# Selecting and gathering routed tokens inside the last attention step, with heavy products among the light units

## The edit

The selection becomes part of the scheduled order of the last step: the products for ties, slots and row numbers use the same ring of accumulators as the maxima, and the flag tiles and the gathers are items of the vector engine's and GpSimd's lists. The flag tiles now use two buffers of 8 tiles, in memory of the attention's front. The pacing constants change. In the tail, the heavy block's parts stand between the light units; a unit's attention rows are loaded once its transposes are done, ahead of the store of its output; the adds of the first four row groups are issued before the last light unit's work on GpSimd.

```diff
-STEP, PACE = 27.53, 31.86
-SOON, LATER, BEHIND = 0.19, 11.5, 1.84
+STEP, PACE = 29.60, 29.94
+SOON, LATER, BEHIND = 0.15, 8.0, 1.44
...
-        ("Vector", "KEY"): [("KEY",)],
+        ("Tensor", "SEL"): [("TIES",), ("SLOTS",)] + [("N", b) for b in range(4)],
+        ("Vector", "KEY"): [("KEY",), ("TIES",), ("SLOTS",)],
+        ("Vector", "HOT"): [("HOT", k) for k in range(16)],
+        ("Vector", "N"): [("N", b) for b in range(4)],
+        ("Pool", "G"): [("G", b) for b in range(4)],
...
-        return 12.09 * PACE
+        return 12.88 * PACE
...
+        if engine == "Tensor" and kind in ("TIES", "SLOTS", "N"):
+            return STEP * (STEPS - 1)
+        if kind == "HOT":
+            return STEP * (STEPS - 0.5) + x[1]
...
             def unit(i, u, more=True):
 
+                if more:
+                    sp.wait_ge(saT_ps, 8 * i + 4 * u + 4)
+                    load_sa(i + 1, u)
                 sp.wait_ge(ob_done, 8 * i + 4 * u + 4)
                 sp.dma_start(ob3[bass.ds(2 * i + u, 1)].rearrange("a p t e -> (a p) t e"), ob[:, u]).then_inc(out_st[u], 16)
                 if more:
-
-                    sp.wait_ge(saT_ps, 8 * i + 4 * u + 4)
-                    load_c(i + 1, u)
+                    load_x(i + 1, u)
...
+                elif kind == "N":
+                    b = item[1]
+                    pe.wait_ge(hot_done, 8 * (b + 1))
+                    for hh in range(2):
+                        for k in range(8):
+                            mm = pe.matmul(psM[:, s, 2 * hh:2 * hh + 2], hot[b % 2][:, k, hh * P:(hh + 1) * P],
+                                           tokid[:, :, 8 * b + k], start=(k == 0), stop=(k == 7))
...
+            transposes_c(0, 0, 0)
+            unit(0, 0)
+            unit(0, 1)
+            gathered(0)
+            heavy_hidden(0, range(4))
+            unit(1, 0)
+            heavy_hidden(0, range(4, NHC))
+            unit(1, 1)
+            heavy_out(0, range(2))
+            unit(2, 0)
+            heavy_out(0, range(2, 4))
+            unit(2, 1)
+            gathered(1)
+            heavy_hidden(1, range(4))
+            unit(3, 0)
+            heavy_hidden(1, range(4, NHC))
+            unit(3, 1, more=False)
+            heavy_out(1, range(4))
...
             gathered_stats(0)
-            unit(B - 1, 1, range(2))
+            unit(0, 0)
             gathered_invert(0)
-            unit(B - 1, 1, range(2, 4))
+            gathered_stats(1)
+            unit(0, 1, range(2))
             gathered_normalise(0)
-            gathered_stats(1)
+            unit(0, 1, range(2, 4))
             gathered_invert(1)
+            unit(1, 0)
             gathered_normalise(1)
...
+            gathered_gates()
+            unit(1, 1)
...
+            heavy_rows(range(2))
+            unit(2, 0)
+            heavy_rows(range(2, 4))
+            unit(2, 1)
+            unit(3, 0)
+            unit(3, 1)
+            heavy_rows(range(4, NSLOT))
...
+            def gather(b):
+
+                if b == 0:
+                    for u in range(2):
+                        pool.wait_ge(pieces_st[u], 64 * (NQ // 2))
+                s, at = place["N", b]
+                pool.wait_ge(free[s], at + 1)
+                for st in (2 * b, 2 * b + 1):
+                    pool.indirect_dma_start(out=xg[:, st, :], out_offset=None, in_=xf,
+                                            in_offset=bass.IndirectOffsetOnAxis(ap=idx[:, st:st + 1], axis=0)).then_inc(g_in[st], 16)
...
             gathered_factors(0)
-            gather(1)
+            unit(1, 0)
             gathered_factors(1)
...
+            unit(1, 1)
+            unit(2, 0)
+            unit(2, 1)
+            unit(3, 0)
+            add_rows(range(4))
+            unit(3, 1)
+            add_rows(range(4, NSLOT))
```

More of the change, by code:

```diff
@@ L176, in ready @@
                               done.get(("landed", ("LV", q))), last if kb == 0 else 0.0)
+            if kind == "TIES":
+                return latest(slot_free(), after(("Vector", ("KEY",))))
+            if kind == "SLOTS":
+                return latest(slot_free(), after(("Vector", ("TIES",))))
+            if kind == "N":
+                return latest(slot_free(), after(("Vector", ("HOT", 4 * x[1] + 3))))
             return slot_free()
         if engine == "Vector":
+            if kind == "HOT":
+                return after(("Vector", ("SLOTS",)) if x[1] < 8 else ("Tensor", ("N", x[1] // 4 - 2)))
             if kind == "KEY":
@@ L214, in ready @@
                 return after(("Pool", ("S", ROUNDS - 1)), ("Pool", ("RA", N_ITERS - 1)))
+            if kind == "G":
+                return after(("Vector", ("N", x[1])))
             if kind == "CX":
@@ L795, in _ @@
                         sp.wait_ge(sa_st[u], 64 * 2)
-                        load_c(0, u)
+                        load_sa(0, u)
+                        load_x(0, u)
                 elif item[0] == "BULK":
@@ L911, in unit, with gathered @@
                         hidden(i if u == 0 else i + 1, 1 - u)
[L913 to L923, removed]
+            def gathered(h):
                 for t in range(4):
@@ L926, in _, with heavy_hidden @@
                     act.wait_ge(gT_ps, st + 1)
-                    nc.scalar.activation(xgT[:, :, st * P:(st + 1) * P], psX[:, st % 2, 0:KE * P].rearrange(
+                    nc.scalar.activation(xgT[:, :, st * P:(st + 1) * P], psG[:, st % 2, 0:KE * P].rearrange(
                         "p (k n) -> p k n", k=KE), ACT.Copy).then_inc(gT_done, 1)
-                for c in range(NHC):
+            def heavy_hidden(h, cs):
+                for c in cs:
                     m = NHC * h + c
@@ L980, in _, with prefix @@
             tile_a(0, 1)
+            def prefix(out_, flags):
+                pe.matmul(out_, earlier[:, :], flags, start=True, stop=False)
+                o, f = (y.rearrange("p (b k) -> p b k", k=8) for y in (out_, flags))
+                for d in range(1, 8):
+                    mm = pe.matmul(o[:, :, d:8], ones[:, :], f[:, :, 0:8 - d], start=False, stop=(d == 7))
+                return mm
             def ring_item(item):
@@ L1007, in ring_item @@
                                        start=(k == 0), stop=(k == KE - 1))
+                elif kind == "TIES":
+                    pe.wait_ge(sl, 7)
+                    pe.wait_ge(consts, N_CONST)
+                    pe.matmul(psM[:, s, 0:2 * NT], ones[:, :], above[:, :, :].rearrange("p w n -> p (w n)"), start=True, stop=True)
+                    mm = prefix(psM[:, s, 2 * NT:3 * NT], above[:, 1, :])
+                elif kind == "SLOTS":
+                    so, to = place["TIES",]
+                    pe.wait_ge(free[so], to + 1)
+                    mm = prefix(psM[:, s, 0:NT], chosen[:, :])
+                elif kind == "N":
[5 more added lines that the diff above has]
+                                           tokid[:, :, 8 * b + k], start=(k == 0), stop=(k == 7))
                 else:
@@ L1101, in project_c, with unit @@
                 mm.then_inc(o_ps, 1)
-            def unit(i, u, more=True, numbers=False):
+            def unit(i, u, more=True):
                 for t in range(4):
-                    if numbers and t == 2:
-                        number_slots()
                     if t < 3:
@@ L1153, in _, with heavy_hidden @@
                     pe.wait_ge(gn_done, st + 1)
-                    if st >= 2:
+                    if t >= 2:
                         pe.wait_ge(gT_done, st - 1)
+                    elif h > 0:
+                        pe.wait_ge(hh_done, NHC * h)
                     elif st == 0:
-                        pe.wait_ge(saT_done, NT)
+                        pe.wait_ge(ot_done, 2 * NQ)
                     for k in range(KE):
-                        mm = pe.transpose(psX[:, st % 2, k * P:(k + 1) * P], xgn[:, st, k * P:(k + 1) * P], ident[:, :])
+                        mm = pe.transpose(psG[:, st % 2, k * P:(k + 1) * P], xgn[st][:, k * P:(k + 1) * P], ident[:, :])
                     mm.then_inc(gT_ps, 1)
+            def heavy_hidden(h, cs):
                 pe.wait_ge(gT_done, 4 * h + 4)
-                for c in range(NHC):
+                for c in cs:
                     m = NHC * h + c
-                    if m >= 2:
+                    if c >= 2:
                         pe.wait_ge(hh_done, m - 1)
-                    elif m == 0:
-                        pe.wait_ge(ot_done, 2 * NQ)
                     for k in range(KE):
@@ L1172, in _, with heavy_out @@
                     mm.then_inc(hh_ps, 1)
-                for t in range(4):
+            def heavy_out(h, ts):
+                for t in ts:
                     st = 4 * h + t
[L1175 to L1180, removed]
+                    o = psH[:, st % 2, 0:E]
+                    if st >= 2:
+                        pe.wait_ge(hv_half, st - 1)
                     for c in range(NHC):
@@ L1363, in keys, with choose @@
```

(147 more changed lines are left out.)

33 lines of the change are left out of this document (17 added, 16 removed).

## The program it belongs to

```python
xn = layernorm(x)
light = ffn(xn, gamma_light, w1_light, b1_light, w2_light, b2_light)    # hidden 128, all tokens
# routing: 50 iterations of coordinate descent on s = xn @ routing_token, then
scores = exp((s + a + b) / EPS)
sel_scores, sel_idx = top_k(scores, 256)                                # per batch
routed = xn[batch, sel_idx]
routed_out = ffn(routed, gamma_heavy, w1_heavy, b1_heavy, w2_heavy, b2_heavy) * sel_scores  # hidden 1024
heavy = zeros_like(xn).at[batch, sel_idx].set(routed_out)
out = x + attention(xn) @ W_out + b_out + light + heavy
```

## The kernel as it stood

| what | value |
| --- | --- |
| time, median of 3 runs | 727.79 us (726.37 to 729.85) |
| the profiled execution: time, span | 727.58 us, 725.9 us |
| busy over the span: TensorE, vector, scalar, GpSimd | 93%, 76%, 56%, 52% |
| last step, 560 to 592 us, busy: TensorE, vector, scalar, GpSimd | 32.00, 7.99, 22.16, 13.35 us |
| 592 to 644 us, busy TensorE; DMA share | 46.34 us; 0.59 |
| 644 to 660 us, busy TensorE | 10.89 us |
| 660 to 716 us, busy TensorE; DMA share | 54.89 us; 0.14 |

### Its profile

One profiled execution on the slowest core, in us unless ns is written; L12 is line 12 of the kernel. 1 busy time (PEld: TensorE's weight loads), 2 busy tenths in 40 slices (PEclk: granted clock), 3 DMA queues, 4 the chain that ended last, 5 costly groups with the idle time before them and its releaser, 6 DMA issues. The chain is left out here.

```text
span 725.9 us, 12455 instructions
## 1 busy us (share of the span) xinstructions
PE 673.3 (93%) x3987; PEld 295.4 (41%) x3987; DVE 552.7 (76%) x1565; ACT 403.6 (56%) x908; POOL 380.2 (52%) x774
## 2 busy tenths in 40 slices
PE   4977999899999997999999999999999999778996
PEld 2643545323333332333333333333333358664745
DVE  4854877899999999999999999999996324643301
ACT  2421221478787783876778777776776753222140
POOL 5678200358676877488677554355453332246203
PEclk9999999999999997999999999999999999999999
DMA  8999866469689589587993664653930515661112
GB/s 276 211 217 221 204 204 189 117 135 143 124 124 181 99 148 154 95 160 128 137 176 61 122 95 56 88 102 48 183 45 8 130 15 190 201 190 58 17 13 30
DMA packets 247057, 92.49 MB, mean 127 GB/s; under 512 B 212992, under 2 KB 232608, under 8 KB 243872
## 3 DMA queue, kind: packets, MB, share of 16 engines
q1 hardware_dynamic: 245456, 89.60, 61.6%
q0 software_dynamic: 1536, 2.10, 1.8%
HBM read 56.65 MB, written 35.01 MB: 126 GB/s over the span
## 5 line engine op out<-in xcount | busy, mean ns | idle before, releaser
L1252 DVE CUSTOM_DVE_ANT_0 ps<-ps,maskrow 128x640 f32<-128x640 f32 (+7 forms) x512 | 374.8, 780 | 26.0 <-PE ps L999 24.3
L871 ACT ACTIVATE strips<-ps 128x512 f32<-128x512 f32 (+1 forms) x608 | 311.2, 577 | 103.6 <-PE ps L1025 91.3
L999 PE MATMUL ps<-QTk,QTq 96*128 96x512 bf16 (+3 forms) x768 | 188.4, 336 | 18.4 <-DVE mx L1252 15.3
L1025 PE MATMUL ps<-QTq,QTk 99*128 99x512 bf16 (+3 forms) x768 | 185.1, 330 | 1.1 <-DMA QTq<-m_d 0.5
L1043 PE MATMUL ps<-strips,vext 128*32 128x512 f32 (+3 forms) x1536 | 162.2, 497 | 0.0
L999 PEld LDWEIGHTS ps<-QTk,QTq 96*128 96x128 bf16 x768 | 51.7, 98 | 173.0 <-DVE mx L1252 150.2
L1025 PEld LDWEIGHTS ps<-QTq,QTk 99*128 99x128 bf16 x768 | 67.6, 98 | 89.9 <-ACT strips L871 44.7
L967 PE MATMUL ps<-shared,xrT 128*128 128x384 f32 (+1 forms) x256 | 96.4, 510 | 5.1 <-DVE shared L1219 5.0
L1677 POOL TENSOR_SCALAR_AFFINE_SELECT strips<-strips 128x512 f32<-128x512 f32 x128 | 79.1, 634 | 36.9 <-ACT strips L871 36.4
L1252 DVE DVE_READ_ACCUMULATOR2_ANT mx<- 128x1 f32 x512 | 72.3, 141 | 0.0
L967 PEld LDWEIGHTS ps<-shared,xrT 128*128 128x128 f32 x256 | 48.0, 198 | 32.6 <-issue 9.3
(11 more groups left out here) (145 smaller groups left out, 680.4 us busy)
## 6 DMA issues: line engine op xcount, KB each, us to landing
qkv_d<-shared SPq DMA_DIRECT2D x32, 384.0 KB, 3.7
pieces_d<-pieces SPq DMA_DIRECT2D x64, 192.0 KB, 3.4
qk<-qkv_d SPq DMA_DIRECT2D x64, 128.0 KB, 3.9
QTq<-pieces_d SPq DMA_DIRECT2D x16, 384.0 KB, 5.1
QTk<-pieces_d SPq DMA_DIRECT2D x16, 384.0 KB, 7.6
vext<-qkv_d SPq DMA_DIRECT2D x16, 256.0 KB, 5.7
QTq<-pieces_d SPq DMA_DIRECT2D x16, 256.0 KB, 5.6
QTk<-pieces_d SPq DMA_DIRECT2D x16, 256.0 KB, 8.4
```

Source lines behind the costliest of these rows:

```text
L871: nc.scalar.activation(dst, src, ACT.Exp, scale=SCALE).then_inc(exp_done, 1)
L999: mm = pe.matmul(psM[:, s, at:at + n], QTq[0:W, f % 3, c * 1024 + qb * P:c * 1024 + (qb + 1) * P], QTk[0:W, f % 3, c * 1024 + k0:c * 1024 ...
L1025: mm = pe.matmul(psE[:, (NE * q + j) % ES, k * n:(k + 1) * n], QTk[0:W + 3, q % 3, c * 1024 + kb * P:c * 1024 + (kb + 1) * P], QTq[0:W + 3 ...
L1252: ins = nc.vector.tensor_tensor_reduce(scores, scores, maskrow[:, 1024 - n:1024], 1.0, MASKED, ALU.add, ALU.max, mx[:, f % 2, 8 * c + qb:8 ...
```

## On the chip

The edit saved 1.1% of the run time.

The changed kernel took 720.07 us (median of 4 runs, 717.35 to 723.36) against 728.17 us of the kernel before, a ratio of 0.9891 with a 95% interval of 0.9843 to 0.9939. The profiled execution took 719.57 us with a span of 717.9 us.

A forecast was written before the change was run, and what follows sets the result against it. TensorE was taken to set the pace, with two holes: closing 14.8 + 1.3 = 16 us would give a floor near 712 us; in-order waits and switches give back 5 to 7 us, so 718 us, range 711 to 727.

The forecast's parts named there:

- 16 us of holes and clock loss: Tail on TensorE: 14.8 us of waiting for loads and the serial gather chain, plus 1.3 us, could close at best.
- 3.8 us of numbering products: TensorE's numbering products, 0.6 + 1.54 + 1.69 us, move from the tail into the busy last step, so no gain.
- the floor is near 712 us: Whole kernel: the best time if both holes and the clock loss close, 16 us; not all of it expected.
- heavy blocks between light units give loads time to land: Tail: interleaved heavy blocks, with attention rows loaded earlier, let transfers finish before the light units need them.
- the step ends about 4 us later: Last step: TensorE is busy all 32 us, so the added 3.8 us of numbering products lengthen it.
- 5 to 7 us are given back by in-order waits and switches: In-order waits in the crowded last step and at light-heavy switches should cost 5 to 7 us of the gain.
- keys start near 557, flags end near 586 and gathers land near 594, just in time: Last step: the search's tighter pace brings keys from 573.99 to near 557; 32 flag tiles take 15.5 us.
- The rival: Keys stay at 574, gathers land near 606, TensorE waits some 12 us: 732 us; slower by over 0.5% given 0.12.

## Review

### Why the prediction was right

The forecast was 718 us (711 to 727) and faster; 720.07 us was measured, a ratio of 0.9891 (0.9843 to 0.9939). The main cause: in the tail, from the first transposes of the light units to the end, TensorE no longer waits for transfers between light units (three waits, 5.6 us) nor for the serial way from the chosen numbers through gather, statistics and normalising (two waits, 4.1 us), and its clock no longer falls under the first heavy products (15.32 us before, 14.03 us now). The tail fell from 133.9 to 118.5 us, against a start that came 7.4 us later. For the transfers a run shows the cause (below). For the serial way it is read from the traces: no run put the gather alone back into the tail. Nor were the other changed pacing constants tried by themselves.

- *That 16 us of holes and clock loss can close in the tail, with 3.8 us of numbering products moved out of it, so that the floor is near 712 us.* Right in kind, but 2 us too much. The numbering products of the kernel before take 5.3 us (0.17, 0.20, 1.54, 0.14, 1.54 and 1.69). The forecast took them from the chain of work, which leaves TensorE for a transfer at 599.60, with 6 of the first 14 products counted (0.62 of 1.54 us), and it left out the three small sets. It also counted the tail's first transposes, 0.59 us, as hole. So some 14 us could close and the floor was near 714 us; those 2 us are about what the forecast was too low by. The changed tail adds up to TensorE's work with little else: 32 light tiles at 1.515 us make 48.5 us, the first transposes 0.6, the heavy products 55.7, two sets of gathered transposes 3.9, four switches 2.6, and 7.35 us from the last product to the end: 118.65 against 118.5 us in the trace. The tail lost 15.4 us; less the 5.3 moved, 10.1 us are net gain there. TensorE's idle time up to the last product makes 8.6 of them (11.9 less 3.3), the heavy products at full clock 1.3.

- *That heavy blocks between light units give loads time to land.* They do, but they are not needed for it, and this is where the prediction's reasoning gave the interleaving too much. With all heavy blocks after the light units, early gather and early loads kept, and the gathered rows' factors and gate scores moved out of the light units' way, the kernel took 0.9889 of the one before (0.9871 to 0.9908), the same as the whole change; its light units waited for no transfer, with up to 339 GB/s moved in a 10 us stretch, and only once, 1.43 us, for GpSimd's factors and bias add. With the light units side by side, loading the attention rows before the store instead of after it was worth 8.5 us by the ratios (1.0159 less 1.0043, of 729.68 us), and four waits for those rows came and went with it. With heavy blocks between the units and the loads after the store, one such wait of 1.68 us is left in the trace; the time was 0.9948 (0.9929 to 0.9966) of the kernel before, so whether the interleaving replaces the early loads wholly stays open. The interleaving costs four switches, 2.6 us; what it saves is cover for the statistics of the gathered rows. With the blocks in a row and that work left in front of the light units' outputs, the tail was 12 us longer (129.3 against 117.3 us), with the granted clock down to 0.68 in a 10 us stretch.

- *That the step ends about 4 us later, and 5 to 7 us are given back by in-order waits and switches.* Right in sum, by parts of which only the switches were named. The tail began 7.4 us later. With GpSimd's bias adds in the last step cut to almost nothing, 41.1 us lay between the last maxima and the tail, against 37.1 us in the kernel before, with TensorE busy in both: 4.0 us of added work. That this is the 4 us of the forecast is in part luck: the numbering products are 5.3 us, and four of the light block's first products, 1.7 us, which the kernel before runs in this stretch, now run near 353 us. With the adds whole it was 42.3 us: 1.2 us are flags that took longer while an add ran. The last 2.1 us are later maxima (557.07 against 554.97). The four products moved ahead may be a part of it; but runs with the same order up to there had the maxima between 555.9 and 558.5 us, and the kernel before has one trace, so it stays unsettled. The switches gave back 2.6 us: with 1.2 and 2.1 us, 5.9 in all.

- *That keys start near 557, flags end near 586 and gathers land near 594, just in time.* Keys started at 557.21, the last flags ended at 588.75, and the last gather was issued by 593.92, to land near 596 (an estimate from the median of 2.8 us from issue to landing). There was more slack than "just in time" says: the first half's gathers were out by 583.68, and its statistics ran at 600.44 without a wait. The keys' start did matter: with the search's old pace they came at 577.78 and the whole gain was gone, 732.49 us, 1.0044 of the kernel before (1.0017 to 1.0071).

- *The rival: late keys, TensorE waiting 12 us for statistics at the tail's start, 732 us.* Its condition was tried with that run, and its time came out, but by another way. The tail lasted 119.5 us, 1.0 us more than in the changed kernel, with a single wait of 0.88 us for attention rows that GpSimd had finished late, behind the gathers. The step grew from 42.3 to 48.8 us: the product for the ties stood next in TensorE's list and held up all behind it for 2.1 us until the keys came, then the granted clock stood at 0.64 and 0.51, near the lower of its two levels (1.2 against 2.4 GHz), for about 8 us. The ties' prefix products took 3.13 us instead of 1.70, and by the chains of both traces these and the products around them 7.8 us instead of 4.3. Later maxima (561.48) made up 4.4 us; part of that may be spread.

### What to carry to other kernels

A hole between units that wait for their transfers can be closed by issuing the load as soon as its buffer has been read. Putting other work between the units left one wait of 1.7 us in the trace here, but each change of stream that followed the heavy block's first products cost 0.65 us through the engine that feeds both. Before crediting an interleaving, run the kernel with the blocks in a row and the same early loads, and take care that side work doesn't stand in front of the outputs there. When a serial chain is moved into a step where every engine has a fixed list, check when its input is ready: an item that comes late holds up all that stands behind it, and here a change of one pacing constant by 6% was worth the whole gain. And when work is read off a chain of what ended last, look the same work up in the engine's timeline: the chain can leave the engine in the middle of it.

### What was not expected of the hardware

Vector operations took longer while GpSimd ran an add over tiles in on-chip memory: pairs of flags took 3.00 us beside a 2.38 us add, and 0.93 us in the same place beside one of 0.22 us. A small operation paid too: in the tail of the changed kernel one on 8 elements per row took 1.89 us beside such an add, where the kernel before has 0.17 us for the same one.

```profile
L1521 DVE TENSOR_SCALAR gu<-gu 128x8 f32<-128x8 f32 x1 | 1.9, 1890 | 0.0
```

The Trainium skill, page "SBUF — State Buffer", section "SBUF: two separate sides", says that GpSimd and the vector engine share one pair of ports as an exclusive lock. It binds a vector operation that runs in a two-port mode or reads two inputs from on-chip memory: whichever engine starts first keeps the pair for its whole instruction, and the other is blocked. The traces agree in the length of the stop: the lost time was that of nearly one whole add, 2.1 and 2.25 us of 2.38 and 2.37. In which mode the flags ran, no run here shows.

TensorE's clock fell after a wait that looks small. With the late keys, 2.1 us of idle before the ties' products were followed by 4 us at 0.64 and 4 us at 0.51, and the products from the ties' to the next light products took 7.84 us instead of 4.28, a loss of about 3.6 us and so more than the wait itself. It does not follow every such wait: in the kernel before, 2.18 us of idle until 629.31, between light tiles, were followed by 1.00. What decides between the two is not shown.
